# Edge loop of a graph layer: unit vectors copied to PSUM ahead of the products that read them

## The diff under test

`units` is a new step of VectorE: it copies the 4 x 3 unit vectors of the coming products from `edge_r` in SBUF to `unit_ps` in PSUM (128x12). `products` reads them there, and waits for that copy. `norms`, which stood between `products` and `dots`, stands between `units` and `products`. The first two groups still read SBUF.

```diff
+        def unit_ps(s):
+            return ps3[:, s, 444:444 + TG * 3].rearrange("p (t m) -> p t m", m=3)
...
-                products_of(s, RING * i + o).then_inc(main.prod, 1)
-
-            def products_of(s, g):
-                r = edge_r[:, bass.ds(TG * g, TG), :].unsqueeze(2).to_broadcast([128, TG, M, 3])
+                if not isinstance(i, int) or o >= 2:
+                    dve.wait_ge(main.units, RING * i + o - 1)
+                    products_of(s, unit_ps((o + 1) % 2)).then_inc(main.prod, 1)
+                else:
+                    products_of(s, edge_r[:, TG * o:TG * o + TG, :]).then_inc(main.prod, 1)
+
+            def units(i, o):
+
+                if not group(i, o) or isinstance(i, int) and o < 2:
+                    return
+                g = RING * i + o
+                if isinstance(i, int) and o == 2:
+                    dve.wait_ge(rows_ready, 1)
+                if not isinstance(i, int) or o >= 7:
+                    dve.wait_ge(main.turn_sums, g)
+                if not isinstance(i, int) or o >= 4:
+                    dve.wait_ge(main.prod, g - 1)
+                dve.tensor_copy(unit_ps((o + 1) % 2), edge_r[:, bass.ds(TG * g, TG), :]).then_inc(main.units, 1)
+
+            def products_of(s, units_of):
+                r = units_of.unsqueeze(2).to_broadcast([128, TG, M, 3])
                 return dve.tensor_tensor(prod[:, :, :, :], xg[:, s, :, 128:320].rearrange("p t (u m) -> p t u m", m=3), r,
                                          ALU.mult)
...
             def step(i, k):
+                units(i, k + 2)
+                norms(i, k - 3)
                 products(i, k + 2)
-                norms(i, k - 3)
                 dots(i, k + 2)
                 inverses(i, k - 3)
```

More of the change, by code:

```diff
@@ L319, in __init__ @@
                 (s.idx, s.prod, s.dot, s.zt_ps, s.zt_sb, s.f_ps, s.o0, s.hid, s.hid_ps, s.hid_t, s.scores, s.neg_top,
-                 s.exp, s.hot, s.norm, s.coef, s.eo, s.sel, s.scattered, s.added, s.turn_heads, s.turn_sums) = (
+                 s.exp, s.hot, s.norm, s.coef, s.eo, s.sel, s.scattered, s.added, s.turn_heads, s.turn_sums, s.units) = (
                     sem(tag + n) for n in ("idx", "prod", "dot", "zt_ps", "zt_sb", "f_ps", "o0", "hid", "hid_ps", "hid_t",
                                            "scores", "neg_top", "exp", "hot", "norm", "coef", "eo", "sel", "scattered",
-                                           "added", "turn_heads", "turn_sums"))
+                                           "added", "turn_heads", "turn_sums", "units"))
         main, wide = GroupSems("", RING), GroupSems("wide_", 1)
@@ L1634, in _ @@
                     dve.wait_ge(wide.gathered[0], 16 * TG * (g + 1))
-                    products_of(0, g).then_inc(wide.prod, 1)
+                    products_of(0, edge_r[:, bass.ds(TG * g, TG), :]).then_inc(wide.prod, 1)
                     dve.wait_ge(wide.prod, g + 1)
```

## The program it belongs to

```
x = x + gnn(layernorm(x), edge_attr_3, ...) + mix(layernorm(x))
x = x + ffn(layernorm(x))          # 8 experts, top 2

# gnn, on 53125 edges; the step around the change:
r    = edge_vector / (norm(edge_vector) + 1e-12)        # unit vector of an edge, 3 values
sh1  = sqrt(3) * r
dot  = einsum('eum,em->eu', x1, sh1) / sqrt(3)          # x1: 64 x 3 values of the source node
...
msgs = softmax(scores) * tp2(h0, h1, sh1)
agg  = segment_sum(msgs, dst)
```

## The kernel as it stood

| | |
|---|---|
| median of 3 runs | 1162.46 us (1160.72 to 1164.76) |
| the profiled execution | 1161.34 us, span 1159.6 us |
| mean granted TensorE clock | 0.959 of full speed |
| busy share of the span: PE, DVE, ACT, POOL | 90%, 66%, 54%, 55% |
| busy share from 300 to 400 us, inside the edge loop: PE, DVE, ACT, POOL | 99%, 92%, 55%, 76% |

### One profiled run, no edit

How to read it: one execution, slowest core, us unless ns; L and a number is a source line. 1 busy time by engine, 2 the same in 40 slices (tenths; PEclk the granted TensorE clock), 3 DMA queues, 4 the chain that set the end, 5 groups by cost and what they waited for, 6 DMA issues and landing times.

```text
span 1159.6 us, 27165 instructions
## 1 busy us (share of the span) xinstructions
PE 1049.0 (90%) x8001; PEld 996.1 (86%) x8002; DVE 761.8 (66%) x1942; ACT 622.8 (54%) x1948; POOL 634.1 (55%) x700
## 2 busy tenths in 40 slices
PE   1267999999999999999998977799999999999993
PEld 1266999999999999999997965799999999999992
DVE  5887999999999999999984658333333333333330
ACT  3429555555555555555554850655555555555550
POOL 2474777777777777777742300344444444444431
PEclk8579999999999999999998989899999999999997
DMA  6532333333333333333320434582222222222224
GB/s 155 165 91 67 111 111 105 108 108 104 110 111 105 111 106 111 108 113 104 107 65 1 124 109 176 184 303 53 36 36 36 36 36 36 36 36 36 36 29 124
DMA packets 47378, 108.51 MB, mean 94 GB/s; under 512 B 13814, under 2 KB 24871, under 8 KB 45160
## 3 DMA queue, kind: packets, MB, share of 16 engines
q0 software_dynamic: 30720, 69.24, 24.1%
q1 hardware_dynamic: 16308, 37.47, 10.1%
q10 hardware_dynamic: 308, 1.28, 0.3%
HBM read 90.88 MB, written 20.27 MB: 96 GB/s over the span
## 4 chain that ended last, share of the span: by engine, by line
PE 43%; issue 15%; DVE 11%; POOL 10%; ACT 9%; DMA 5%; DVEq 4%; SPq 1%; POOLq 0%; ACTq 0%
PE ps L961 17%; PE ps L975 16%; POOL xg L556 10%; ACT e L1115 5%; DMA xg<-xn_rows,idx_st 3%; DVEq L1551 3%; PE ps L813 1%; PE ps L864 1%; DVE neg_top L1452 1%; PE ps L860 1%; PE ps L945 1%; DMA x_sb<-in_x 1%; ACT agg L1148 1%; PE ps L889 1%; DVE prod L1431 1%
## 5 line engine op out<-in xcount | busy, mean ns | idle before, releaser
L556 POOL DMA_INDIRECT xg<-xn_rows,idx_st x416 | 416.6, 1001 | 170.9 <-issue 124.6
L813 PE MATMUL ps<-sel,xg 128*128 128x120 f32 x2496 | 298.4, 276 | 3.8 <-DVE sel L1540 1.3
L813 PEld LDWEIGHTS ps<-sel,xg 128*128 128x128 f32 x2496 | 286.8, 192 | 10.0 <-issue 9.2
L961 PEld LDWEIGHTS ps<-xst,w_st 128*128 128x128 f32 x1792 | 210.3, 193 | 5.6 <-issue 2.8
L1266 ACT ACTIVATE ht_sb<-ps,b_cur 128x128 f32<-128x128 f32 x448 | 127.7, 368 | 162.7 <-PE ps L961 162.7
L961 PE MATMUL ps<-xst,w_st 128*128 128x128 f32 x1792 | 210.9, 276 | 2.3 <-ACT ht_sb L1266 1.7
L1115 ACT ACTIVATE e<-ps,neg_top 128x65 f32<-128x65 f32 x416 | 125.0, 315 | 160.9 <-DVE neg_top L1452 142.8
L975 PE MATMUL ps<-w_sb,ht_sb 128*128 x896 | 202.8, 379 | 0.8 <-DVE y_sb L1845 0.8
L626 POOL DMA_INDIRECT sum_rows<-y_sb,put_st x56 | 109.2, 1950 | 146.1 <-DVE y_sb L1848 135.9
L975 PEld LDWEIGHTS ps<-w_sb,ht_sb 128*128 128x128 f32 x896 | 166.5, 191 | 21.4 <-issue 1.2
L1845 DVE TENSOR_TENSOR y_sb<-ps,b_bc 128x256 f32<-128x256 f32 x56 | 23.7, 424 | 184.2 <-PE ps L975 184.2
(11 more groups left out here) (271 smaller groups left out, 1347.9 us busy)
## 6 DMA issues: line engine op xcount, KB each, us to landing
w_sb<-in_L_ffn_W SPq DMA_DIRECT2D x16, 1024.0 KB, 6.9
xg<-xn_rows,idx_st POOLq DMA_INDIRECT x416
x_sb<-in_x SPq DMA_DIRECT2D x5, 560.0 KB
xn_rows<-xn_sb SPq DMA_DIRECT2D x5, 560.0 KB
xn_t<-xn_rows SPq DMA_DIRECT2D x25, 112.0 KB
expert_in_rows<-xf_sb SPq DMA_DIRECT2D x12, 224.0 KB
sum_rows<-x_sb SPq DMA_DIRECT2D x12, 224.0 KB
out<-sum_rows SPq DMA_DIRECT2D x3, 560.0 KB
```

Of the source, the lines that this page charges most:

```text
L556: pool.indirect_dma_start(xg[:, s, tt, M:M + D], None, xn_dram, bass.IndirectOffsetOnAxis(ap=idx_st[:, s, tt:tt + 1], axis=0)).then_inc(ma ...
L813: mm = pe.matmul(ps3[:, s, col:col + n], xg[:, r, tt, lhs0:lhs0 + 128], sel[:, s, lo:lo + n], start=(tt == 0), stop=(tt == TG - 1))
L961: mm = pe.matmul(h_of(c), w1_st[:, s, kc, c, :], xst[:, s, kc, :], start=(kc == 0), stop=(kc == 1))
```

## Expected

GpSimd and VectorE run neck and neck; VectorE was to become the bound. Added operations, 17 to 23 us, against 8 us of gather waits and up to 3 us idle: 8.5 us more likeliest, 1171 us, range 1156 to 1181 us.

## Timing with the edit

Slower: a run takes 3.8% more time than it did.

The kernel got slower: 1206.86 us (median of 8 runs, 1202.44 to 1209.22) against 1162.59 us before (8 runs, 1159.86 to 1164.76), a ratio of 1.0379 with a 95% interval of 1.036 to 1.0397, or 44.3 us.

A forecast was written before the change was run, and what follows sets the result against it.

The forecast's parts named there:

- VectorE pays 0.16 to 0.22 us in each step: In the edge loop, copy plus normaliser ahead of the products add this in each of 104 steps, 17 to 23 us.
- The normaliser in front costs its 0.1 us: Normaliser moved ahead of the products: free where it stood before, it now costs 0.1 us a step.
- Products from PSUM stop stretching gathers: GpSimd's gathers in the edge loop fall from 1.00 to about 0.96 us; most of VectorE's 8.0 us of waiting goes.
- VectorE takes over as the pace: The edge loop goes from GpSimd's pace, part of the time, to a slower one of VectorE's; likeliest 8.5 us more.

## Afterwards

### Why the prediction was wrong

The forecast was 1171 us, 8.5 us slower, within 1156 to 1181 us; the measured time is 1206.86 us, 44.3 us slower. The direction was right and the size was not. The forecast added small operations of VectorE, 17 to 23 us in all, and took off waits for gathers and idle time, up to 11 us. It left out one term altogether and took another too small.

**The main cause was not among its terms: VectorE fetches its loop's instructions anew.** The new copy and its waits make one turn of VectorE's loop 342 records of the trace long instead of 322 (operations, waits, register arithmetic and the branch) and move its start by 13, and part of its code is fetched again in every turn: 58 packets on the instruction queue instead of 21, and pauses of about 3 us right behind the loop's branch, 20.2 us in 7 of them. With 77 idle fills at the start of VectorE's program, which leave the loop as it is and move its code, the same changed kernel took 1180.93 us instead of 1206.86 us, with 22 packets: 25.9 of the 44.3 us. The opposite trial agrees: 30 fills ahead of the unchanged loop of the kernel before gave 56 packets, and 1171.29 us instead of 1161.77 us. The Trainium skill (Runtime: NRT & Kernel Launch, section "Instruction fetch mechanics") describes, for most engines, an instruction memory of two blocks of 16 KiB or 256 instructions, filled in sequence, and a stall where a taken branch finds its target outside them. The trace agrees with the stall at the branch, at about 3 us, but not with the size of a block: the packets here are of about 8 KB (0.30 MB more for 37 more), and within a turn the later ones come 121 to 131 records apart, and there the measurement decides.

**"VectorE pays 0.16 to 0.22 us in each step" was mis-sized, and is the rest of the loss.** With the fetches out, the changed kernel is 19.2 us slower than the kernel before (1180.93 against 1161.77 us), where the forecast had 6 to 15 us, and a turn of 10 steps takes 53.1 us; VectorE's own pace before, in the turns where it did not wait for gathers, was 49.8 us. That is 0.33 us a step. The forecast took the copy and the normaliser for two operations of 0.08 to 0.11 us each. What it lacked is that the products wait for the copy: they start 0.29 us behind the copy's start, also where they are made to read SBUF and only the wait is left; with the normaliser taken from between the two it is still 0.30 us and the time only 2.9 us less. With the copy one operation earlier, ahead of the messages, the shifted changed kernel took 1154.95 us, 26.0 us less than with the copy right ahead of its reader. The place of the copy, not the copy, costs it.

**"The normaliser in front costs its 0.1 us" was too simple.** Moved alone in the kernel before, it left the time at 1162.57 us (ratio 0.9996, 0.9982 to 1.001): the waits for gathers fell from 8.0 to 1.4 us in exchange. Where the copy stands right ahead of the products, it hides in the wait for it (2.9 us in all, as above).

**"Products from PSUM stop stretching gathers" held.** The mean gather went from 1001 to 980 ns, and with the fetches out to 971 ns; with the products' operand back in SBUF it was 1030 ns. The Trainium skill (GPSIMD Engine Reference, section "Specifications") says that GpSimd's SBUF interface is shared with VectorE, with contention where a VectorE instruction has two SBUF inputs; the trace agrees, at 59 ns a gather. The forecast of about 0.96 us was close, and the 8.0 us of waits for gathers went. But the same run shows that it was worth nothing once VectorE set the pace: 1179.34 us with the stretched gathers, 1180.93 us without.

**"VectorE takes over as the pace" held, too,** in kind: the products have no wait for a DMA left in the changed kernel.

The whole 44.3 us are thus 25.9 us of instruction fetches, 26.0 us for a copy placed right ahead of its reader, and 7.6 us gained by all that is left of the change. The last part is a difference of whole kernels (1154.95 us against 1162.56 us before) and was not taken apart. The parts come from a chain of kernels that differ in one thing each; in another order they could differ a little, since pauses, waits for rows and waits for ScalarE cover one another.

What stays open: the exact rule by which a loop fits. An estimate from the traces: behind the branch of the unchanged loop with 30 fills ahead, the later fetches of a turn come at about 43, 171 and 300 records, so the code seems to be fetched in pieces of 128 records (8 KB), with an edge there. VectorE's records ahead of the loop number 252 before the change, 282 with the 30 fills, 265 in the changed kernel and 342 with its 77 fills. Counted from that edge, both loops that are fetched anew (282 and 265) touch four pieces, and both that are not (252 and 342) touch three. No run sought the limit, and whether the loop's added length alone or its moved start alone would do was not tried. Whether the products must read PSUM for the 1154.95 us was not tried either.

### What to carry to other kernels

Before adding instructions to a hardware loop, or even ahead of one, look at the packets of the instruction queue and at the pauses without a releaser ahead of the first operation of a turn; if they rise together, shift the loop's code or shorten it before judging the change. A small operation that feeds a large one on the same engine costs the time until the wait for its result is over (0.29 us here), not its cadence (0.08 us): put another operation, or a gap that is there anyway, between the two. Two engines at nearly the same pace hide each other's gains: what a shorter gather brings is bounded by VectorE's own pace.

### What the hardware showed that was not expected

- A loop of 342 VectorE records took 56.7 us a turn at one place of its code and 53.1 us 77 instructions further on.
- 30 instructions ahead of a loop of 322 records, in idle time at the start, cost the kernel 9.5 us (1161.77 to 1171.29 us).
- A 128x12 copy, 0.17 us long, delays its reader to 0.29 us behind its start; between `sel` and the messages it delays nothing (1.11 us from start to start with it and without).
- The products took 954 ns in the median with their second operand in PSUM (946 ns with the copy ahead of the messages) and 951 to 958 ns with it in SBUF; it is the gathers of GpSimd that differed, by 59 ns in the mean (971 against 1030 ns).
